# Lookup rounds in four banks, weight preparation on two engines, and turns as plain products

## The diff under test

1. Lookups: four PSUM banks instead of two; a round of ten-lane tables holds three (tile, field) pairs instead of two, so there are 7 such rounds instead of 10; the copy of the picked lane goes from VectorE to ScalarE, two rounds behind, and into `looked_tens` instead of `emb`, from which `lay_out` copies it on.
2. Weights: ScalarE halves `w0`, casts `sel`, `w0restr` and `w0h`; VectorE adds, subtracts and makes `w0l`. The products of `selt` come after all lookups. The split of the dense input comes behind the weights, and the DMAs that spread it come after tile 0's x.
3. Tile 0's four turned pieces are copied by VectorE and ScalarE in turn.
4. `keep_busy` and its 27 products are gone.
5. A turn is a plain fp32r product with a rounded identity `ident_r` instead of a transpose of float32, in all tiles.
6. Tiles 6 to 11 are laid out at fill 17 instead of 14, and so turned before fills 19, 20, 22, 23 instead of 16, 18, 20, 22; tiles 12 and 13 keep fill 17.
7. Five groups of `xdiag` are cleared by VectorE instead of four, and at other places; the lane ids are loaded before the eight-lane tables.

```diff
-            return 22 if t <= 2 else 20 if t == 3 else 17 if t <= 5 or t >= TILES - 4 else 14
+            return 22 if t <= 2 else 20 if t == 3 or t >= TILES - 2 else 17
...
+        def lookup_bank(r):
+            return (gps + x1ps)[r % LBANKS]
+        def pairs_of(r):
+            first = TEN_ROUND * (r - FIRST_ROUNDS)
+            return range(first, min(first + TEN_ROUND, TEN_PAIRS))
...
+            def look_up(r):
+                pe.wait_ge(hot_made, last_job(r) + 1)
+                wait(pe, looked_made, r + 1 - LBANKS)
+                out = lookup_bank(r)
...
-                    last = pe.transpose(zps[n % ZBANKS][0:XZ, a * P:(a + 1) * P], x2[:, DX * k + a, :].bitcast(F32), ident[:])
+                    last = pe.matmul(zps[n % ZBANKS][0:XZ, a * P:(a + 1) * P], x2[:, DX * k + a, :], ident_r[:], start=True, stop=True)
...
-            def keep_busy(n):
-                for _ in range(n):
-                    pe.matmul(mps[:], w0h[:, 0, :], w0h[:, 0:4, :].rearrange("k c n -> k (c n)"), start=True, stop=True)
-            pe.wait_ge(w0_made, 4)
-            keep_busy(IDLE_FIRST)
+            pe.wait_ge(w0_high, 1)
+            pe.wait_ge(ident_rounded, 1)
             pe.wait_ge(ident_made, 2)
             pe.wait_ge(sel_made, 1)
             for k in range(TX):
                 turn_x(0, k)
-                if k > 0:
-                    keep_busy(IDLE_TURN)
             for s in range(AHEAD):
                 sum_pairs(s)
-            pe.wait_ge(w0_made, 5)
-            keep_busy(IDLE_SUMS)
+            pe.wait_ge(w0_low, 1)
...
+            def keep(r):
+                act.wait_ge(halved, halvings(r + 1))
+                if FIRST_ROUNDS <= r < HEAD_ROUNDS:
+                    j = pairs_of(r)
+                    out = looked_tens[:].rearrange("b t f d -> b (t f) d")[:, j[0]:j[-1] + 1, :]
+                    act.copy(out, lookup_bank(r)[:, 0:len(j) * TEN * D].rearrange("b (a l d) -> b a l d", l=TEN, d=D)[:, :, 0, :]
+                             ).then_inc(looked_made, 1)
...
-            for n in range(JOBS):
-                one_hot(n)
+            made = 0
+            for r in range(ROUNDS):
+                while made <= last_job(r):
+                    one_hot(made)
+                    made += 1
+                if r >= KEPT:
+                    keep(r - KEPT)
+            act.wait_ge(w0_added, 1)
+            act.mul(w0, w0, 0.5).then_inc(w0_halved, 1)
+            for r in range(ROUNDS - KEPT, ROUNDS):
+                keep(r)
+            act.wait_ge(sel_in, 16)
+            act.copy(sel[:], self_).then_inc(sel_made, 1)
+            act.wait_ge(diag_fixed, 1)
+            act.wait_ge(rest_added, 1)
+            act.copy(w0restr[:], w0rest)
+            act.copy(w0h[:], w0).then_inc(w0_high, 1)
             for g in range(CLEARED_ACT + CLEARED_DVE, GROUPS):
                 clear(g)
             act.wait_ge(ones_made, 3)
             lay_out(0)
+            for k in range(1, TX, 2):
+                act.wait_ge(x_turned, k + 1)
+                act.copy(*x2t_and_turned(0, k)).then_inc(x2t_first, 1)
...
+            split_dense()
             split_x(0)
-            for k in range(TX):
+            for k in range(0, TX, 2):
                 copy_x2t(0, k)
```

More of the change, by code:

```diff
@@ L1 @@
+import struct
 from contextlib import ExitStack
@@ L69 @@
 LCOLS = LT * P
-FIRST_JOBS, PAIR_JOBS, LAST_JOBS = len(EIGHTS), len(TENS) // 2, len(EIGHTS)
-HEAD_JOBS = FIRST_JOBS + PAIR_JOBS
+FIRST_JOBS, TEN_PAIRS, LAST_JOBS = len(EIGHTS), len(TENS) * TEN_TILES, len(EIGHTS)
+TEN_JOBS, TEN_ROUND = TEN_PAIRS // LT, 3
+HEAD_JOBS = FIRST_JOBS + TEN_JOBS
 JOBS = HEAD_JOBS + LAST_JOBS
-ROUNDS = FIRST_JOBS + 2 * PAIR_JOBS + LAST_JOBS
+FIRST_ROUNDS = FIRST_JOBS
+HEAD_ROUNDS = FIRST_ROUNDS + -(-TEN_PAIRS // TEN_ROUND)
+ROUNDS = HEAD_ROUNDS + LAST_JOBS
 OHS = 3
-W0_JOB = 10
+LBANKS, KEPT = 4, 2
 EIGHT_BITS, TEN_BITS = (4, 2, 1), (8, 4, 2, 1)
-CLEARED_ACT, CLEARED_DVE = 7, 4
-IDLE_FIRST, IDLE_TURN, IDLE_SUMS = 14, 3, 4
+CLEARED_ACT, CLEARED_DVE = 7, 5
 def dlrm_tower(nc, ids, ids_looked, pick, lanes, tens, eights, lane_ids, dense_t, tables, select, select_t, w0_first, w0_second, w1, w_top1, b_top1, w_top2, b_top2, w_top3, y):
@@ L99, in dlrm_tower @@
         emb = [sb(f"emb{u}", [P, FIELDS, D]) for u in range(2)]
+        looked_tens = sb("looked_tens", [P, TEN_TILES, len(TENS), D])
         looked_eights = sb("looked_eights", [P, EIGHT_TILES, len(EIGHTS), D])
@@ L127, in dlrm_tower @@
         ident = sb("ident", [P, P])
+        ident_r = sb("ident_r", [P, P], F32R)
         early = gt[1][:].rearrange("p m b -> p (m b)")
@@ L164, in dlrm_tower @@
         ids_in = [sem(f"ids_in{k}") for k in range(2)]
-        ident_made, ones_made, zeros_made, diag_cleared = sem("ident_made"), sem("ones_made"), sem("zeros_made"), sem("diag_cleared")
+        ident_made, ident_rounded, ones_made, zeros_made, diag_cleared = sem("ident_made"), sem("ident_rounded"), sem("ones_made"), sem("zeros_made"), sem("diag_cleared")
         w0_in, w0b_in, rest_in = sem("w0_in"), sem("w0b_in"), sem("rest_in")
@@ L175, in dlrm_tower @@
         terms_in, biases_in = sem("terms_in"), sem("biases_in")
-        w0_made, w0_halved, diag_summed = sem("w0_made"), sem("w0_halved"), sem("diag_summed")
+        w0_added, w0_halved, diag_summed, diag_fixed = sem("w0_added"), sem("w0_halved"), sem("diag_summed"), sem("diag_fixed")
+        rest_added, w0_high, w0_low = sem("rest_added"), sem("w0_high"), sem("w0_low")
         emb_in = [sem(f"emb_in{u}") for u in range(2)]
@@ L180, in dlrm_tower @@
         diag_in = [sem(f"diag_in{h}") for h in range(HALVES)]
-        x_turned, x2t_copied = sem("x_turned"), sem("x2t_copied")
+        x_turned, x2t_copied, x2t_first = sem("x_turned"), sem("x2t_copied"), sem("x2t_first")
         s_summed = sem("s_summed")
@@ L198, in lay_out_fill @@
         def lay_out_fill(t):
-            return 22 if t <= 2 else 20 if t == 3 else 17 if t <= 5 or t >= TILES - 4 else 14
+            return 22 if t <= 2 else 20 if t == 3 or t >= TILES - 2 else 17
         def turn_fills(t):
-            return {14: (16, 18, 20, 22), 17: (19, 20, 22, 23), 20: (21, 22, 23, 24), 22: (23, 24, 24, 24)}[lay_out_fill(t)]
+            return {17: (19, 20, 22, 23), 20: (21, 22, 23, 24), 22: (23, 24, 24, 24)}[lay_out_fill(t)]
         def turns_before(s):
@@ L223, in entry_of_turn, with x2t_and_turned, wait_turned_copied @@
             return places["turn", TX * t + k]
+        def x2t_and_turned(t, k):
+            src = zps[entry_of_turn(t, k) % ZBANKS][0:XZ, :]
+            return (x2t[t % 2][:, :, k * DX:(k + 1) * DX, :].rearrange("k q d b -> k d q b"),
+                    src.rearrange("k (d q b) -> k d q b", d=DX, q=QUARTERS))
+        def wait_turned_copied(pe, t, k):
+            if t > 0:
+                pe.wait_ge(x2t_copied, TX * t + k + 1 - TX // 2)
+            elif k % 2:
+                pe.wait_ge(x2t_first, k // 2 + 1)
+            else:
+                pe.wait_ge(x2t_copied, k // 2 + 1)
         def wait_bank_free(pe, n):
@@ L231, in wait_bank_free @@
                 else:
-                    pe.wait_ge(x2t_copied, k + 1)
+                    wait_turned_copied(pe, *divmod(k, TX))
         def fields_gathered(t):
@@ L243, in job_bank, with last_job, rounds_done @@
             return zps[n % 2]
[L245 to L251, removed]
+        def lookup_bank(r):
[3 more added lines that the diff above has]
+            return range(first, min(first + TEN_ROUND, TEN_PAIRS))
+        def last_job(r):
+            if r < FIRST_ROUNDS:
+                return r
+            if r < HEAD_ROUNDS:
+                return FIRST_JOBS + pairs_of(r)[-1] // LT
+            return HEAD_JOBS + r - HEAD_ROUNDS
+        def rounds_done(n):
+            return max(r for r in range(ROUNDS) if last_job(r) == n or
+                       FIRST_ROUNDS <= r < HEAD_ROUNDS and FIRST_JOBS + pairs_of(r)[0] // LT == n) + 1
         def halvings(r):
-            tens_rounds = min(max(r - FIRST_JOBS, 0), 2 * PAIR_JOBS)
-            return len(TEN_BITS) * tens_rounds + len(EIGHT_BITS) * (r - tens_rounds)
+            return sum(len(TEN_BITS) if FIRST_ROUNDS <= a < HEAD_ROUNDS else len(EIGHT_BITS) for a in range(r))
         def since(s, lag, every):
@@ L281, in _ @@
             sp.dma_start(eye, pick).then_inc(eye_in, 16)
+            sp.dma_start(lane_of, lane_ids).then_inc(lane_ids_in, 16)
             sp.dma_start(eights_sb.rearrange("h f r -> h (f r)"), eights).then_inc(eights_in, 16)
-            sp.dma_start(lane_of, lane_ids).then_inc(lane_ids_in, 16)
             sp.dma_start(tens_sb.rearrange("h f r -> h (f r)"), tens).then_inc(tens_in, 16)
-            sp.wait_ge(pads_made, 4)
+            sp.wait_ge(pads_made, 3)
             sp.dma_start(w0, w0_first[0:SUMS, :].rearrange("(c k) n -> k c n", k=P)).then_inc(w0_in, 16)
@@ L303, in _ @@
             sp.dma_start(b2_sb[:], b_top2).then_inc(top_in, 16)
[L305 to L316, removed]
             def send_y(t):
```

(166 more changed lines are left out.)

1 line of the change is left out of this document (removed).

## What the kernel has to compute

```python
e = stack([tbl_f[ids[:, f]] for f in range(39)], axis=1)      # 2048 x 39 x 16
def cin(X0, Ws):                                              # Ws = [W0 (39*39 x 128), W1 (39*128 x 128)]
    Xi, res = X0, []
    for W in Ws:
        z = einsum('bmd,bnd->bdmn', X0, Xi).reshape(B, 16, 39 * Xi.shape[1])
        Xi = einsum('bdp,po->bod', z, W)
        res.append(Xi)
    return concatenate(res, axis=1).sum(axis=-1)              # 2048 x 256
h = concatenate([cin(e, [W0, W1]), dense_ctx], axis=1)        # 2048 x 272
h = relu(h @ W_top1 + b_top1)                                 # 512
h = relu(h @ W_top2 + b_top2)                                 # 256
y = h @ W_top3                                                # 2048 x 1
```

## Baseline

| what | value |
|---|---|
| time, median of 3 runs | 832.0 us (830.62 to 832.09) |
| the profiled execution's own time | 831.61 us |
| its span | 829.4 us |
| TensorE busy | 800.1 us (96%) |
| TensorE weight loads | 703.2 us (85%) |
| VectorE busy | 546.9 us (66%) |
| ScalarE busy | 522.5 us (63%) |
| GpSimd busy | 543.2 us (66%) |
| chain that ended last, by engine | PE 93%, DVE 4%, issue 1%, DMA 1%, ACT 1% |

### Profiler output for the unedited kernel

One profiled execution on the slowest core, in us unless ns is written; L12 is line 12 of the kernel. 1 busy time (PEld: TensorE's weight loads), 2 busy tenths in 40 slices (PEclk: granted clock), 3 DMA queues, 4 the chain that ended last, 5 costly groups with the idle time before them and its releaser, 6 DMA issues.

```text
span 829.4 us, 13676 instructions
## 1 busy us (share of the span) xinstructions
PE 800.1 (96%) x4942; PEld 703.2 (85%) x4942; DVE 546.9 (66%) x1009; ACT 522.5 (63%) x1011; POOL 543.2 (66%) x570
## 2 busy tenths in 40 slices
PE   6879898989999999999999999999999999999998
PEld 4558697878988989898988989898898989898897
DVE  5868756656667676666757666666766676666840
ACT  6549655656666575756657575766657575765821
POOL 6777777777777777777777777777777777400000
PEclk9989999999999999999999999999999999999999
DMA  5732212121211212121212112121121212111000
GB/s 132 192 89 40 70 24 70 24 57 21 71 23 24 70 23 61 23 65 24 70 23 71 24 23 56 23 71 23 24 71 23 63 22 63 21 61 20 17 1 1
DMA packets 67005, 38.95 MB, mean 47 GB/s; under 512 B 50768, under 2 KB 63041, under 8 KB 66938
## 3 DMA queue, kind: packets, MB, share of 16 engines
q1 hardware_dynamic: 48890, 33.43, 15.0%
q0 software_dynamic: 18048, 4.66, 7.1%
HBM read 22.04 MB, written 15.99 MB: 46 GB/s over the span
## 4 chain that ended last, share of the span: by engine, by line
PE 93%; DVE 4%; issue 1%; DMA 1%; ACT 1%; SPq 0%; ACTq 0%; DVEq 0%
PE mps L463 17%; PE zps L418 11%; PE x1ps L430 11%; PE x1ps L431 11%; PE x1ps L432 11%; PE gps L452 5%; PE gps L450 5%; PE gps L451 5%; PE x1ps L437 3%; PE mps L486 3%; PE zps L409 3%; PE x1ps L427 2%; PE mps L475 2%; PE mps L476 2%; DVE gps L668 1%; PE gps L381 1%
## 5 line engine op out<-in xcount | busy, mean ns | idle before, releaser
L355 POOL DMA_INDIRECT emb<-tbl_dram,ids_all x564 | 542.6, 962 | 172.9 <-issue 171.7
L564 ACT ACTIVATE zh<-zps 128x512 fp32r<-128x512 f32 x384 | 229.4, 597 | 158.2 <-PE zps L418 156.7
L749 DVE TENSOR_TENSOR zl<-zps,zh 128x512 fp32r<-128x512 f32 x384 | 263.0, 685 | 56.1 <-ACT zps L565 53.7
L565 ACT ACTIVATE zps<-zps 128x512 f32<-128x512 f32 x384 | 229.0, 596 | 0.0
L769 DVE COPY gt<-gps 128x320 f32<-128x320 f32 x256 | 125.0, 489 | 147.3 <-PE gps L452 145.5
L418 PE MATMUL zps<-x2t,sel 80*128 80x512 f32 x384 | 170.3, 444 | 4.4 <-DVE x2t L743 3.8
L463 PE MATMUL mps<-gt,w_sb 128*128 128x128 f32 x1248 | 161.4, 275 | 0.0
L463 PEld LDWEIGHTS mps<-gt,w_sb 128*128 128x128 f32 x1248 | 156.6, 191 | 4.0 <-issue 0.2
L430 PE MATMUL x1ps<-zh,w0h 128*128 128x512 f32 x384 | 152.6, 397 | 0.0
L431 PE MATMUL x1ps<-zh,w0l 128*128 128x512 f32 x384 | 151.9, 396 | 0.0
L432 PE MATMUL x1ps<-zl,w0h 128*128 128x512 f32 x384 | 150.4, 392 | 0.0
(11 more groups left out here) (95 smaller groups left out, 732.6 us busy)
## 6 DMA issues: line engine op xcount, KB each, us to landing
xrows<-x SPq DMA_DIRECT2D x16, 960.0 KB, 3.8
xdiag<-xrows SPq DMA_DIRECT2D x256, 40.0 KB
emb<-tbl_dram,ids_all POOLq DMA_INDIRECT x564
wt<-w_top_dram SPq DMA_DIRECT2D x2, 512.0 KB
gt<-tens_dram SPq DMA_DIRECT2D x1, 781.2 KB
gt<-w_first_dram SPq DMA_DIRECT2D x1, 384.0 KB, 12.2
dense<-part_rows SPq DMA_DIRECT2D x6, 64.0 KB
gt<-w_second_dram SPq DMA_DIRECT2D x1, 320.0 KB
```

What stands on the lines that cost most here:

```text
L355: pool.indirect_dma_start(emb[u][:, f, :], None, tables[f], bass.IndirectOffsetOnAxis(ap=ids_all[:, t, f:f + 1], axis=0)).then_inc(emb_in[ ...
L564: act.activation(zh[:, s % ZRING, :], src, ACT.Square).then_inc(zh_made, 1)
L565: act.activation(src, src, ACT.Square).then_inc(zf_made, 1)
L749: dve.tensor_tensor(zl[:, s % ZRING, :], src, zh[:, s % ZRING, :], ALU.subtract).then_inc(zl_made, 1)
```

## A guess before measuring

TensorE was taken to bound the kernel from about 60 us on, the head (VectorE and small waits) before. 832 minus 7 (head), plus 2 (clock), minus 6 (turns) gave 821 us, within 812 to 830 us.

## Measured

Slower: a run takes 0.78% more time than it did.

The changed kernel takes 838.54 us (median of 4 runs, 837.59 to 839.85), the kernel before 832.05 us (830.62 to 834.36). The ratio is 1.0078, with a 95% interval of 1.0061 to 1.0094: the change costs about 6.5 us. The profiled execution took 837.59 us and has a span of 835.3 us, 5.9 us more than before.

What follows compares the result with a forecast made beforehand.

Steps and rivals of the forecast that it cites:

- moves nothing, as TensorE is busy anyway: Body, later laying out of x for tiles 6 to 11: claimed to change no time.
- The size of the turns: Body, all 256 turns as plain fp32r products: about 0.07 us instead of 0.10 us each, 6 to 8 us less.
- The head's gain: Up to the first pair sum: shorter lookups, no unread products, copies on two engines; x near 46 us, pair sum 7 us earlier.
- The price of the unread products: Turns and first fills after the unread products go: 1.2 GHz for some microseconds, costing 1.5 to 3 us.
- strongest way to the other side: Body: a short fp32r product needs four cycles per column, 0.21 us; body gains 28 us, kernel near 855 us; slower overall 0.18.

## Review

### Why the prediction was wrong

The prediction was 821 us, within 812 to 830 us, and the kernel took 838.5 us: a gain was forecast and a loss came.

**The main cause was left out of the sum.** The prediction said of the later laying out of x that it "moves nothing, as TensorE is busy anyway", and looked at tiles 6 to 11 alone. The same line of the diff (`or t >= TILES - 2`) moves tiles 14 and 15 from fill 17 to fill 20, which the list of the change doesn't name either. This was the step that failed. A tile laid out at fill 20 is turned before fills 21, 22, 23 and 24, so the last turn falls behind the tile's last fill. In the changed kernel TensorE waits 1.4 us for x's low part, and then twice 0.8 us for the copies of the turned x, before it can go on with pair sums; the step from tile to tile grows from 47.4 to 51.0 us, twice, which is 7.2 us. With these two tiles back at fill 17 the changed kernel took 827.2 us, faster than before (ratio 0.9959); with only these two tiles at fill 20 the kernel before took 838.4 us (ratio 1.0093). The price stood in the trace of the kernel before: its tile 3 is laid out at fill 20, and the outputs on either side of that turn are 199.18 - 148.22 = 51.0 us apart, where later ones are 47.4 us apart. These are rows of SyncE's timeline of the kernel before:

```profile
148.22 0.27 SPq L320 DMA_DIRECT2D y_dram<-y_tile  x1
199.18 0.26 SPq L320 DMA_DIRECT2D y_dram<-y_tile  x1
246.56 0.26 SPq L320 DMA_DIRECT2D y_dram<-y_tile  x1
```

"TensorE is busy anyway" is an observation made with the layout at fills 14 and 17. It doesn't tell how late the layout may come.

For tiles 6 to 11, moved from fill 14 to 17, the statement held nearly: the changed kernel's steps there are 47.42 us, those before 47.35 us. Against the kernel before with plain turns alone, where these tiles keep fill 14 and take 47.27 us, it is 0.15 us a tile, about 0.9 us in all.

Without the late layout of the two tiles the forecast time would still have been missed, by 6 us: 827.2 us instead of 821 us, though it lies inside 812 to 830 us. That is about the size of the next term.

**The size of the turns was wrong.** All 256 turns of x became plain fp32r products. The prediction took 6 to 8 us off because a fp32r product of 512 columns passes at near one cycle per column, and applied this rate to 128 columns. With plain turns as the only change the kernel took 832.4 us, ratio 1.0016 (1.0003 to 1.0029), and a tile 47.27 us instead of 47.35 us. From the first of the four turns to the product behind them it is about 0.45 us (513.13 to 513.59 us in that kernel), 0.11 us for one turn. With the eight products ahead of them it is 1.26 us (from 512.33 us); in the kernel before the same sequence with transposes takes 1.25 us (509.93 to 511.18 us). No gain is left of the term. Why a short product doesn't reach the rate of a long one wasn't separated; the weight load of 120 columns, which now takes 184 ns instead of 138 ns, is a candidate.

**The head's gain was there, a little smaller.** Forecast were x ready near 46 us and the first pair sum 7 us earlier. VectorE finished x at 46.6 us, and the first pair sum came at 50.91 us, 5.5 us earlier. The seven ten-lane rounds took 9.0 us (22.04 to 31.02 us), estimated were 8.7 us. What was missing are the turns, which ran at half clock: from the first turn to the first pair sum it took 4.1 us (46.78 to 50.91 us), and 2.7 us (46.61 to 49.33 us) with 32 unread products put back and the clock full. How the gain is shared among the four banks, the weight preparation and the copies on two engines wasn't separated.

**The price of the unread products was somewhat undersized.** Forecast were 1.5 to 3 us for turns and first fills at half clock. The clock stood at 0.50 from about 41 to 57 us, and it was down a second time (0.57) between 88 and 92 us, after TensorE had waited for tile 1's x and its copies. From the first pair sum to tile 0's output the changed kernel took 95.4 us instead of the 91.9 us of the kernel before, 3.5 us more. From x ready to tile 0's output it took 99.5 us, and 94.6 us with tiles 14 and 15 back at fill 17 and 32 unread products put back, where the clock was full: together with the slow turns the low clock costs 5 us in these traces. The second drop wasn't foreseen, and it isn't the doing of the missing products alone: it also came in the kernel before with only the late layout, and in the kernel before with only plain turns, which both keep all unread products, and there the same stretch took 92.7 and 93.5 us. By an estimate from these figures the second drop costs 1 to 1.6 us and the first 3.3 to 4 us, a little more than forecast.

The Trainium skill, "TensorE: Matmul & The Clock Gate", section "Part 4: PE-mode transpose", says that transposes don't count as work of TensorE in the way in which products do. Plain turns could have been hoped to keep the clock for this reason. No run here tests that: in the changed kernel the clock was already at 0.50 when the sixteen plain turns began, and it stayed there through them and through the fills until about 57 us; in the kernels with unread products between the turns it was full at 54 to 56 us with transposes and with plain turns alike.

Put together from the profiled executions: -5.5 us up to the first pair sum, +3.5 us up to tile 0's output, +0.6 us up to tile 11's, +7.2 us for tiles 14 and 15, 0 us to the end: +5.8 us, the spans differ by 5.9 us.

The forecast's strongest way to the other side was a turn of four cycles per column, with the kernel near 855 us. The kernel did end on that side, but for another reason; the plain turns weren't slow, as the 832.4 us with them alone show.

### What to carry to other kernels

Read every condition of a changed schedule for each index that it moves, and look for an iteration that already has the new setting: the interval between its outputs is the price, measured. A stage that never waits tells that its inputs come early enough, not how much later they may come. A rate measured on long products shouldn't be carried to short ones without a row of that size. Where filler products are removed, price the half clock up to the point at which a trace shows the clock full again, and look for the next gap too.

### What the runs showed of the hardware that wasn't expected

The moment at which TensorE's products become fast at the start differs from execution to execution, and it moves the whole kernel. In the profiled execution of the changed kernel with tiles 14 and 15 back at fill 17, eight of the eight-lane lookup products took 1.16 us from 14 us on, instead of 1.97 us; in that of the changed kernel itself, whose code up to there is the same, they were slow until about 19 us. TensorE's timeline of the first, then of the second at 18.91 us:

```profile
11.83 1.97 PE L415 MATMUL gps<-gt 125*128 125x128 f32 x8
...
14.04 1.16 PE L415 MATMUL x1ps<-gt 125*128 125x128 f32 x8
```

```profile
18.91 1.77 PE L415 MATMUL gps<-gt 125*128 125x128 f32 x8
```

A round of these lookups takes about 1.4 us at the fast rate and 2.5 us at the slow one, and x was ready 2.6 us earlier in the first execution. The kernel before shows the same: with only the layout of tiles 14 and 15 changed, its first pair sum came at 54.41 us instead of 56.37 us, in code that is the same. The granted clock reads 1.00 there in all these profiles, so only the durations of the products tell, and that it is the clock isn't shown. The Trainium skill, "TensorE: Matmul & The Clock Gate", section "What's actually happening", gives 1.2 and 2.4 GHz as the two levels and says that the moment of the rise varies between runs; 1.16 us against 1.97 us for the same eight products, and the two different moments, would fit it, though the granted clock of the profile doesn't show it. Differences of 2 to 3 us between two of these kernels should therefore be read behind x, not from the start of the span.

The clock doesn't fall behind every gap of the same shape. In the kernel before TensorE did nothing at 84 to 86 us, at the change from tile 0 to tile 1, and the granted clock stayed at 1.00; with only the layout of tiles 14 and 15 changed it did nothing at 82 to 84 us, and the clock was 0.58 in the next 2 us. One profiled execution therefore doesn't tell whether a change has moved such a drop.

Short fp32r products of 128 columns follow each other every 0.11 us at full clock, like float32 transposes of the same shape, and every 0.20 us at half clock (four in 0.80 us), while 512 columns take about 0.23 us at full clock.
